# Layer norm 1, the decays and the input projection as one stage of a Mamba-2 plus ternary feed-forward layer

### What does this kernel compute?

```python
x = x + mamba(_layernorm(x))          # x: (8, 2048, 2048) float32, one row of the batch per core
x = x + ffn(_layernorm(x))

def mamba(u):
    gate, hBC, dt = split(u @ in_proj_w, [4096, 4096 + 6144])     # in_proj_w: 2048 x 10304
    hBC = silu(depthwise_conv4(hBC, conv_w) + conv_b)
    hs, Bmat, Cmat = split(hBC, [4096, 4096 + 1024])               # 64 heads of 64, 8 groups of 128
    dt = softplus(dt + dt_bias);  A = -exp(A_log)
    y = chunked_scan(hs * dt, A * dt, Bmat, Cmat) + D * hs          # decays: exp of cumulated A * dt
    yf = y * silu(gate)
    return norm_w * (yf * rsqrt(mean(yf ** 2) + 1e-6)) @ out_proj_w

def ffn(u):                                                         # wu, wg, wd: scale * {-1, 0, 1}
    return (silu(u @ wu.T) * (u @ wg.T)) @ wd.T                     # scale = mean(|W|) of each matrix
```

### What was edited?

The joins between layer norm, dt and fused go. In layer norm 1 there are four x buffers instead of three; ScalarE normalises (scale and bias) instead of VectorE, and the work is staggered by one tile more; the transposes use PSUM banks 0 to 3. Only two constants are awaited first; GpSimd's queue loads the others, which are awaited in the decay chain. The dt matmuls of a tile follow the transposes of the next tile. TensorE runs three slabs before the decay matmuls, which take banks 3 to 7; the other engines take up their parts of the chain there. The tables `dec_s` and `eac_s` are laid out by head, and written with 8 DMAs instead of 64. During the last round of a group, each slab's load is issued between GpSimd's steps, right after its place is free, instead of five in a row. The ScalarE jobs run half a round later, and the last three come in round 32. Some places in SBUF move. The core of the diff:

```diff
--- before.py
+++ after.py
...
     def act_consts(self, e):
-        for dst, src in self.consts:
+        for dst, src in self.consts[:2]:
+            e.dma_start(out=dst, in_=src).then_inc(self.s_first, 16)
+        e.wait_ge(self.s_first, 32)
+
+    def pool_consts(self, e):
+        for dst, src in self.consts[2:]:
             e.dma_start(out=dst, in_=src).then_inc(self.s_const, 16)
-        e.wait_ge(self.s_const, 16 * len(self.consts))
-        e.activation(self.c_expa[:, :], self.c["alog128"], AF.Exp)
+
+    def wait_consts(self, e):
+        e.wait_ge(self.s_const, 16 * (len(self.consts) - 2))
 
...
     def x_buf(self, tt):
-        return self.vf(112 + 8 * (tt % 3), 2048)
+        return self.vf(112 + 8 * (tt % 4), 2048)
 
     def xl1(self, tt):
-        return self.vb(136 + 4 * (tt % 2), 2048)
+        return self.vb((181, 192)[tt % 2], 2048)
+
+    def st1(self, tt):
+        return self.vf(189 + 0.25 * (tt % 4), 64)
 
...
     def ln1_bank(self, tt, half):
-        return self.pb[4 + 2 * (tt % 2) + half].bitcast(BF16)
+        return self.pb[2 * (tt % 2) + half].bitcast(BF16)
 
...
         for tt in range(16):
-            if tt >= 3:
-                e.wait_ge(self.s_lnx, tt - 2)
+            if tt >= 4:
+                e.wait_ge(self.s_lnx, tt - 3)
             e.dma_start(out=self.x_buf(tt), in_=self.x_in[tt * 128:(tt + 1) * 128, :]
-                        ).then_inc(self.s_x[tt % 3], 16)
+                        ).then_inc(self.s_x[tt % 4], 16)
 
     def dve_ln1(self, e):
-        for tt in range(17):
+        for tt in range(18):
             if tt < 16:
-                st = self.st2[:, 40 * (tt % 2):40 * (tt % 2) + 40]
+                st = self.st1(tt)
                 xs = self.x_buf(tt)
-                e.wait_ge(self.s_x[tt % 3], 16 * (tt // 3 + 1))
+                e.wait_ge(self.s_x[tt % 4], 16 * (tt // 4 + 1))
                 for b in range(4):
...
                 e.bn_aggr(st[:, 32:34], st[:, 0:24]).then_inc(self.s_lnst, 1)
-            if tt:
-                self.dve_ln1_evict(e, tt - 1)
-            if tt < 16:
-                e.wait_ge(self.s_lnrs, 2 * tt + 2)
-                if tt >= 2:
-                    e.wait_ge(self.s_lntr, 2 * tt - 2)
-                e.tensor_scalar(self.xl1(tt), xs, st[:, 32:33], st[:, 34:35],
-                                ALU.subtract, ALU.mult).then_inc(self.s_lnx, 1)
+            if 0 < tt < 17:
+                st = self.st1(tt - 1)
+                e.wait_ge(self.s_lnrs, 2 * tt)
+                e.tensor_scalar(st[:, 36:37], st[:, 32:33], st[:, 34:35], -1.0, ALU.mult, ALU.mult
+                                ).then_inc(self.s_lnb, 1)
+            if tt > 1:
+                self.dve_ln1_evict(e, tt - 2)
 
...
     def act_ln1(self, e):
-        for tt in range(17):
+        for tt in range(18):
             if tt < 16:
-                st = self.st2[:, 40 * (tt % 2):40 * (tt % 2) + 40]
+                st = self.st1(tt)
                 e.wait_ge(self.s_lnst, 5 * tt + 5)
...
                              ).then_inc(self.s_lnrs, 1)
+            if 0 < tt < 17:
+                st = self.st1(tt - 1)
+                e.wait_ge(self.s_lnb, tt)
+                if tt > 2:
+                    e.wait_ge(self.s_lntr, 2 * tt - 4)
+                e.activation(self.xl1(tt - 1), self.x_buf(tt - 1), AF.Identity, scale=st[:, 34:35],
+                             bias=st[:, 36:37]).then_inc(self.s_lnx, 1)
+            if tt > 1:
+                e.wait_ge(self.s_lntr, 2 * tt - 2)
+                e.activation(self.xlnT()[:, 8:16, (tt - 2) * 128:(tt - 1) * 128],
+                             self.ln1_bank(tt - 2, 1).rearrange("p (k c) -> p k c", c=128), AF.Copy
+                             ).then_inc(self.s_lnevA, 1)
+
+    def pe_ln1(self, e):
+        e.wait_ge(self.s_first, 32)
+        for tt in range(17):
+            if tt < 16:
+                e.wait_ge(self.s_lnx, tt + 1)
+                if tt >= 2:
+                    e.wait_ge(self.s_lnevV, tt - 1)
+                    e.wait_ge(self.s_lnevA, tt - 1)
+                for k in range(16):
+                    tr = e.transpose(self.ln1_bank(tt, k // 8)[:, (k % 8) * 128:(k % 8 + 1) * 128],
+                                     self.xl1(tt)[:, k * 128:(k + 1) * 128], self.c["ident_b"])
+                    if k % 8 == 7:
+                        tr.then_inc(self.s_lntr, 1)
+            if tt == 1:
+                e.wait_ge(self.s_wdt, 16)
             if tt:
-                e.wait_ge(self.s_lntr, 2 * tt)
-                e.activation(self.xlnT()[:, 8:16, (tt - 1) * 128:tt * 128],
-                             self.ln1_bank(tt - 1, 1).rearrange("p (k c) -> p k c", c=128), AF.Copy
-                             ).then_inc(self.s_lnevA, 1)
-
-    def pe_ln1(self, e):
-        for tt in range(16):
-            e.wait_ge(self.s_lnx, tt + 1)
-            if tt >= 2:
-                e.wait_ge(self.s_lnevV, tt - 1)
-                e.wait_ge(self.s_lnevA, tt - 1)
-            for k in range(16):
-                tr = e.transpose(self.ln1_bank(tt, k // 8)[:, (k % 8) * 128:(k % 8 + 1) * 128],
-                                 self.xl1(tt)[:, k * 128:(k + 1) * 128], self.c["ident_b"])
-                if k % 8 == 7:
-                    tr.then_inc(self.s_lntr, 1)
+                self.pe_dt_raw(e, tt - 1)
+
+    def pe_dt_raw(self, e, tt):
+        e.wait_ge(self.s_lnevV, tt + 1)
+        e.wait_ge(self.s_lnevA, tt + 1)
+        for k in range(16):
+            mm = e.matmul(self.pb[6 + tt // 8][:, (tt % 8) * 64:(tt % 8 + 1) * 64],
+                          self.xlnT()[:, k, tt * 128:(tt + 1) * 128],
+                          self.wdt[:, k * 64:(k + 1) * 64], start=(k == 0), stop=(k == 15))
+        if tt == 15:
+            mm.then_inc(self.s_dmm, 1)
 
...
     def pe_dt(self, e):
-        e.wait_ge(self.s_wdt, 16)
-        for tt in range(16):
-            for k in range(16):
-                mm = e.matmul(self.pb[6 + tt // 8][:, (tt % 8) * 64:(tt % 8 + 1) * 64],
-                              self.xlnT()[:, k, tt * 128:(tt + 1) * 128],
-                              self.wdt[:, k * 64:(k + 1) * 64], start=(k == 0), stop=(k == 15))
-        mm.then_inc(self.s_dmm, 1)
         e.wait_ge(self.s_dtV, 3)
...
         for b in range(8):
-            mm = e.matmul(self.pb[b // 4][:, (b % 4) * 128:(b % 4 + 1) * 128],
+            if b == 4:
+                e.wait_ge(self.s_dtA, 4)
+            mm = e.matmul(self.pb[3 + b // 4][:, (b % 4) * 128:(b % 4 + 1) * 128],
                           self.t1[:, b * 128:(b + 1) * 128], self.c["cums_pos"],
...
         e.tensor_copy(self.by_group(sp), h168(self.t2)).then_inc(self.s_spt, 1)
+
+    def dve_dt_split(self, e):
         e.wait_ge(self.s_dtA, 7)
-        e.tensor_tensor(self.r1, self.P[:, 0:1024], self.split[0], ALU.subtract
+        e.tensor_tensor(self.r1, self.P[:, 1536:2560], self.split[0], ALU.subtract
                         ).then_inc(self.s_dtV, 1)
...
             for cp in range(2):
-                for g in range(8):
-                    r = cp * 64 + g * 8
-                    src = self.split[k][r:r + 8, :].rearrange("h (c l) -> h c l", c=8)
-                    dst = self.eac_s[:, cp, g] if k == 3 else self.dec_s[:, cp, g, k]
-                    e.dma_start(out=dst.transpose([1, 0, 2]), in_=src).then_inc(self.s_tab, 16)
-        e.wait_ge(self.s_tab, 16 * 67)
-
+                src = self.split[k][cp * 64:cp * 64 + 64, :].rearrange("h (c l) -> h c l", c=8)
+                dst = self.eac_s[:, cp] if k == 3 else self.dec_s[:, cp, k]
+                e.dma_start(out=dst.transpose([1, 0, 2]), in_=src).then_inc(self.s_tab, 16)
+        e.wait_ge(self.s_tab, 16 * 11)
 
...
     def pe_fused(self, e):
-        e.wait_ge(self.s_dtA, 7)
-        e.wait_ge(self.s_dtV, 4)
         for m in range(34):
...
                         self.pe_slab(e, m, j)
+                    if m + hf == 0 and i == 2:
+                        self.pe_dt(e)
                     if i < 2 and i in steps:
...
 
+        if q == 0:
+            e.wait_ge(self.s_dtA, 7)
+            e.wait_ge(self.s_dtV, 4)
         e.wait_ge(self.s_sm[q % 2], 32 * (q // 2 + 1))
...
             e.memset(self.xc(v), 0.0).then_inc(self.s_clr, 1)
+        self.dve_dt(e)
         last = None
...
                     self.dve_conv(e, v + 1)
+                    if v == 0:
+                        self.dve_dt_split(e)
                 if 1 in steps:
...
         e.wait_ge(self.s_clr, 8)
-        e.wait_ge(self.s_tab, 16 * 67)
-        for i in range(3):
-            self.load_job(e, i)
+        self.act_dt(e)
         last = None
...
                 steps, ahead = dict(self.steps_of(m, hf)), dict(self.steps_of(m, hf + 1))
-                v, n, job = 6 * m + 3 * hf, 10 * m + 5 * hf, 3 * (2 * m + hf)
+                v, n, job = 6 * m + 3 * hf, 10 * m + 5 * hf, 3 * (2 * m + hf) - 3
                 if m < 32:
...
                 if m < 32:
-                    self.act_job(e, job)
```

(117 more changed lines are left out.)

### What does the profiler show before the change?

The page is one execution under the profiler, slowest core; times in us unless marked ns, Lnnn a source line. Parts: engine busy times, 40 slices in busy tenths (PEclk is TensorE's granted clock), DMA queues, the critical chain, the costliest instruction groups (busy, mean ns, idle before and its releaser), DMA issues.

```text
span 4988.4 us, 66683 instructions; the slowest of 8 cores (4914.6 to 4988.4 us)
## 1 busy us (share of the span) xinstructions
PE 4683.1 (94%) x24284; PEld 2229.1 (45%) x24284; DVE 2292.7 (46%) x2700; ACT 1354.7 (27%) x1978; POOL 634.1 (13%) x670
## 2 busy tenths in 40 slices
PE   3799899899999799999999999988999999999999
PEld 2345444444454445554444444433344444444444
DVE  5478777677787722226666666544410000000000
ACT  1466666566666424420000000000000000000000
POOL 0033332333332300000000000000000000000000
PEclk9899999999999899999999999999999999999999
DMA  7486877877877599857777777776742222222333
GB/s 188 113 190 169 188 182 175 181 174 193 189 174 183 159 319 293 281 191 230 229 229 228 228 228 228 263 228 222 225 135 76 76 76 76 76 76 76 110 116 112
DMA packets 255633, 883.91 MB, mean 177 GB/s; under 512 B 37840, under 2 KB 58832, under 8 KB 222416
## 3 DMA queue, kind: packets, MB, share of 16 engines
q1 hardware_dynamic: 131760, 475.59, 33.4%
q10 hardware_dynamic: 80640, 235.99, 15.7%
q0 software_dynamic: 42912, 168.05, 11.4%
HBM read 747.14 MB, written 174.59 MB: 185 GB/s over the span
## 4 chain that ended last, share of the span: by engine, by line
PE 83%; DMA 10%; DVE 3%; issue 1%; ACTq 1%; SPq 1%; ACT 1%; POOLq 1%; DVEq 0%; POOL 0%
PE pb L1349 35%; PE pb L585 17%; PE pb L1368 16%; PE pb L1066 8%; DMA arena<-dec_s 3%; DMA out<-arena 2%; PE pb L614 1%; DMA arena<-wu 1%; PE pb L618 1%; PE pb L636 1%; ACTq L1179 1%; PE pb L640 1%; DMA arena<-eac_s 1%; DMA arena<-wd 1%; DMA arena<-wg 1%
## 5 line engine op out<-in xcount | busy, mean ns | idle before, releaser
L1349 PE MATMUL pb<-arena 128*128 128x512 bf16 x8128 | 1754.9, 379 | 0.1
L1349 PEld LDWEIGHTS pb<-arena 128*128 128x128 bf16 x8128 | 795.3, 98 | 959.0 <-issue 0.6
L585 PE MATMUL pb<-arena 128*128 128x512 bf16 x5120 | 1177.6, 384 | 28.8 <-ACT arena L864 21.8
L1368 PE MATMUL pb<-arena 128*128 128x512 bf16 x4096 | 905.5, 384 | 44.0 <-DVE arena L1397 28.1
L585 PEld LDWEIGHTS pb<-arena 128*128 128x128 bf16 x5120 | 501.7, 99 | 616.8 <-issue 64.6
L1436 ACT ACTIVATE arena<-pb,c_scal 128x1024 bf16<-128x1024 f32 x128 | 142.5, 1114 | 2109.0 <-PE pb L1349 1571.2
L1385 DVE TENSOR_TENSOR arena<-arena,pb 128x1024 bf16<-128x1024 bf16 x128 | 156.3, 1221 | 1121.9 <-PE pb L1349 1105.9
L1368 PEld LDWEIGHTS pb<-arena 128*128 128x128 bf16 x4096 | 403.4, 99 | 545.8 <-issue 75.5
L707 DVE SCALAR_TENSOR_TENSOR arena<-arena,c_convw 128x512 f32<-128x512 bf16 (+2 forms) x576 | 510.4, 886 | 88.3 <-ACT arena L866 47.9
L1066 PE MATMUL pb<-arena 128*128 128x512 bf16 x2048 | 481.1, 382 | 25.1 <-DMA arena<-ynT_s 18.0
L1281 DVE SCALAR_TENSOR_TENSOR arena<-arena,c_scal 128x2048 bf16<-128x2048 f32 x192 | 451.5, 2352 | 20.4 <-DVE arena L1278 0.5
(11 more groups left out here) (112 smaller groups left out, 3003.7 us busy)
## 6 DMA issues: line engine op xcount, KB each, us to landing
tern_s<-arena POOLq DMA_DIRECT2D x192, 512.0 KB, 8.1
arena<-tern_s SPq DMA_DIRECT2D x192, 512.0 KB, 4.2
arena<-wd ACTq DMA_DIRECT2D x128, 512.0 KB, 8.3
arena<-wu SPq DMA_DIRECT2D x64, 1024.0 KB, 6.0
arena<-wg SPq DMA_DIRECT2D x64, 1024.0 KB, 8.1
arena<-wd SPq DMA_DIRECT2D x64, 1024.0 KB, 7.8
arena<-wps POOLq DMA_DIRECT2D x80, 512.0 KB, 20.2
arena<-x SPq DMA_DIRECT2D x32, 1024.0 KB, 8.7
```

Source lines behind the costliest of these rows:

```text
L585: mm = e.matmul(self.pb[n % 3], w[:, k * 128:(k + 1) * 128], self.xlnT()[:, k, tb * 512:(tb + 1) * 512], start=(k == 0), stop=(k == 15))
L1349: mm = e.matmul(self.pb[b + 2 * part + blk], self.ring(t)[:, k * 128:(k + 1) * 128], self.xT()[:, 4 * blk:4 * blk + 4, k, :], start=(k == ...
L1368: mm = e.matmul(self.pb[tt], self.h(8 * g8 + es)[:, tt * 128:(tt + 1) * 128], self.ring(2 * m + es // 4)[:, (es % 4) * 512:(es % 4 + 1) * ...
```

### What were the times without the change?

| what | value |
|---|---|
| time, median of 3 runs | 4985.35 us (4982.5 to 5689.45) |
| the profiled execution: time, span of its slowest core | 4990.05 us, 4988.4 us |
| busy in the span: TensorE, VectorE, ScalarE, GpSimd | 94%, 46%, 27%, 13% |
| first 60 us: TensorE busy, DMA share, GB/s | 13.73 us, 0.63, 198 |
| 120 to 170 us: TensorE busy, DMA share, GB/s | 23.22 us, 0.22, 51 |
| 400 to 800 us: TensorE busy, granted clock | 373.17 us, 0.96 |
| VectorE on one tile of layer norm 1: statistics, aggregate, eviction, normalising | 2.46, 0.26, 0.63, 1.35 us |
| dt matmuls (256 of them), start and length | 114.47 us, 9.34 us |
| the decay chain: first VectorE step, last write of a table issued until | 123.91 us, 172.7 us |

### What was predicted before the run?

The prediction took the first 184 us and seven changes of group to lie on the path setting the end, with TensorE's projection waiting there. 70 + 25 - 3 = 92 us gave 4892 us, between 4850 and 4930.

### Faster or slower?

Faster: a run takes 0.66% less time than it did.

The changed kernel takes 4962.71 us (median of 7 runs, fastest 4954.16) against 4986.45 us (median of 7) for the kernel before; the ratio is 0.9934, with a 95% interval of 0.9914 to 0.9954. That is faster by 0.7%, where 1.9% was predicted.

What follows compares the result with a forecast made beforehand.

Steps and rivals of the forecast that it cites:

- The start: First 184 us, before the projection's fourth slab: 71 us less, about 8 us of table waits against 7 that go; 70 us gained.
- the fourth slab: Projection slab behind the decay matmuls at the start: would begin near 105 us instead of 176.3, 71 us less.
- Layer norm: Layer norm 1 at the start: begins near 11 us, takes 4.2 us a tile, ends near 84 us instead of 104.
- The 4.95 us a tile for VectorE: VectorE's time per row tile in layer norm before the change: 2.46 statistics, 1.35 normalising, the rest aggregate and eviction.
- 8 us of waiting for the decay tables: After the shortened start: the first decays may wait some 8 us for their tables.
- 7 us of waits after the fourth slab: Kernel before, right after 176 us: about 7 us of waits that would go.
- The changes of group: Seven changes, TensorE waiting 66.8 us for decay rows: same bytes moved earlier and more evenly, 25 us gained, clock included.
- The last jobs: Last three jobs moved behind the projection: a cost of perhaps 3 us.

### Why was the prediction wrong?

Some words first. A slab is one of the 80 blocks of the input projection's weights. TensorE works on ten of them, a group, in four rounds of 512 tokens, and the next ten are loaded during the last round; this is a change of group. The "fourteen rounds" are the seven in which slabs are loaded and the seven after them. Decay rows are small loads (6 KB) that TensorE needs in every round. Cores 0 and 1, 2 and 3, and so on are called pairs.

The forecast was 92 us: 70 from a shorter start, 25 from easier changes of group, less 3 for the last jobs. It chose the right sign, but the slowest core of the two profiled executions gained 31.5 us (4988.4 to 4956.9), the median core 19.8, and the runs 0.7%.

- **The start, 70 us forecast: 54 came.** That the normalising on ScalarE, the dt matmuls within layer norm and three slabs ahead of the decay matmuls together shorten the start is right: the fourth slab starts 62 us earlier, where 71 was forecast. Layer norm ended near 90 us and not 84: the first activation could start only at 12.8 us, when its constant had landed, and VectorE waited for x 16.4 us in ten waits. (The 4.95 us a tile for VectorE was too much by its own terms: 2.46, 1.35, 0.26 and 0.63 are 4.70; a tile took 4.66 us on average, where 4.2 was forecast.) Another 8 us went by the eleventh slab. I had set 8 us of waiting for the decay tables against 7 us of waits after the fourth slab that go; of these the trace of the kernel before has 3.4. The tables were there in time, but ScalarE stood 16.9 us for the weights of its first job. Moving that job later started the eleventh slab 12.4 us earlier, and nothing of it was left at the end.
- **The changes of group, 25 us forecast as gained: 22 were lost. This is the step that failed.** I argued that the same bytes, moved earlier and more evenly, wait less. With only the one-by-one loads put on the kernel before, it took 0.9996 of its time: waits went out of the round after the loads and into the load round, and their sum stayed. And I left out what the rest of the change does to these rounds. With the change in full but the loads five in a row, the fourteen rounds took 782 us instead of 714, and the kernel was no faster than before (1.0007).
- **Cause of that loss, as far as it was shown.** It is TensorE waiting, mostly for decay rows that land late while slabs load. Over the fourteen rounds it waited 88.5 us instead of 63.8. The pair of small loads with these rows took 16.3 us in a load round from issue to the last completion, 9.6 before (means). With no slabs loaded after the first group, the fourteen rounds took 625.5 us, and each load round 44.6. In the kernel before, these waits depend on the neighbour core. The odd core of each pair comes out of the table writes some 8 us behind the even one, so the two load their slabs at different times. Delaying the even cores by 10 us, with nothing else touched, brought the pairs together (7.8 us apart on average over the changes, where it was 21.2). It cost the mean core 30 us beyond the added work, against the kernel before on the same chip (two runs of each). The changed kernel has no such offset: its pairs came 3 us apart to the first change.
- **What stays open.** That the lost offset is what cost the changed kernel its 22 us is not shown. With its odd cores delayed by 12 us the pairs came 13 us apart to the first change, but the fourteen rounds took 736.3 us against 736.0, and the two at the first change 109.2 against 111.4, where the kernel before took 101.5. Its run times point the other way: the mean core gained 31 us on the kernel before of that chip, although half of the cores did 12 us more, where the changed kernel gained 17 in the profiled executions. With one-by-one loads the changed kernel took 736 us for the fourteen rounds and the kernel before 716, with TensorE's waits for decay rows at 71.8 and 45.4 us. With loads in a row and the pairs 7 to 8 us apart it was 782 against 754. Some 20 to 28 us thus may belong to something else of the change. Neither the old place of the job's load (776.6 against 782.0, loads in a row) nor the old layout of the tables (739 against 738, one-by-one loads) accounted for it. The bytes do not either: each core moved about 20 MB in two such rounds in every kernel that loads slabs. The start itself, the jobs that run half a round later and the order in which the streams then run were not taken apart.
- **The last jobs, 3 us forecast: 2.4 measured** (lead 32.1 at the last slab, 29.7 at the first matmul of out_proj), which is within the scatter.
- **The feed-forward part** was taken as unchanged; there the median core lost another 9 us of its lead. No run was made on that.

So the main cause of the measured outcome: the shorter start is worth 54 us on TensorE, and 22 us of it go in longer waits for decay rows at the changes of group. Anything of it is kept only because the slabs are loaded one by one, since with the loads in a row the changes of group gave all of it back (ratio 1.0007 against 0.9934).

The pairs of cores are the ones of which the Trainium skill says, in "Trainium Architecture — The Big Picture", section "The hierarchy (trn2)", that they share an HBM stack (NC0 with NC1, NC2 with NC3). The traces agree as to who matters to whom: in the kernel before, with the mean of each change taken off, distance and length of the rounds correlate at -0.84 for these pairs and at -0.22 for 0 with 2. The "HBM Reference", section "Specifications (TRN2)", of the Trainium skill gives each core of a pair about 358 GB/s when both stream. At a DMA share of 0.96 or more, the stretches of 11 us read here counted 163 to 250 GB/s on a core, bytes as written, so no run here shows that this limit was reached; whether a shared part of the way was full, and which, stays open.

### What carries over to other kernels?

A wait that looks like pure loss can keep cores apart in time. Before removing one that falls differently on neighbouring cores, compare the start of the same work on all cores: bringing the pairs together by a delay of 10 us, with nothing else changed, cost the mean core 30 us. Judge a change in parts: loading the slabs one by one was worth nothing alone (0.9996 of the time), and with the rest of the change it was the whole gain (0.9934 against 1.0007). And when waits move from one round to the next, add up both rounds before calling either a gain.

### What did the runs show of the hardware?

- The length of two rounds of ten slabs, in the first of which ten slabs are loaded (five in a row, twice), differed with the nearness in time of two neighbouring cores. In the kernel before it was 96.9 us when the pair was over 30 us apart, and 108.4 when its even cores had been delayed and the pair was less than 5 us apart (traced on another chip). The kernels with the new start, loaded in the same way, took 115.1 us at less than 5 us. Each core moved about 20 MB in the two rounds in every case.
- Pairs drift apart by themselves: from 10.4 to 31.9 us over the seven changes of slabs in the kernel before, from 3.3 to 23.7 in the changed one; without slab loads they stayed within 3 to 7.
- The decay rows, 6 KB, landed in 4.9 us in a quiet round and 9.6 in a round with slab loads in the kernel before, and in 5.7 and 16.3 us in the changed one (means of all cores, from the issue of the first of two loads to the last completion). The broadcasts of the decays (256 KB, for VectorE) took about as long. The line of the trace for the broadcast's landing (min, median, max) in the kernel before and, below it, in the changed one:

```profile
DMA to landing us min/median/max: 3.3/5.5/23.1
```

```profile
DMA to landing us min/median/max: 3.5/6.8/34.3
```

The median moved by 1.3 us and the longest by 11.
